# Four layers over pairs of graphs: own buffers for L0 and L2, fixed PSUM places and a new order of the steps

## What was changed

L0 and L2 get buffers of their own (ht_hi, ht_lo, h_l, gated, exp_adj, small). To make room, z lies in h_l, L0's logits and exponentials in gated, L0's relu rows in m_all, L2's in h_s, and the input tiles of L1 and L3 hold their residual sums in place of a_z; L3's output is stored from x3. Semaphores count by layer. A job has a fixed PSUM tile (PLACES) instead of the next of two; L0 and L2 keep tiles 0 and 1, L1 and L3 tiles 2 and 3. WALK is written anew.

```diff
+PLACES = {
+    0: "L2.T0 L2.S1 L2.hr1 L2.hs1 L0.I L0.mL0 L0.U0 L0.C0 L0.mR1 L0.U1 L2.I L2.S0 L2.hr0 L2.hs0",
+    1: "L2.C0 L2.hl1 L2.X1 L2.C1 L0.mR0 L0.H0 L0.T0 L0.mL1 L0.H1 L0.C1 L2.hl0 L2.X0",
+    2: "L1.I L1.Q L3.T L1.S0 L1.V L1.X0 L1.X1 L1.P0 L1.X2 L1.X3 L1.P1 L1.T L1.Y L3.S0 L3.S2 L3.X1 L3.P0",
+    3: "L3.X3 L3.P1 L1.K L3.Y L1.S1 L1.S2 L1.S3 L3.I L3.Q L3.K L3.V L3.S1 L3.X0 L3.S3 L3.X2",
+}
...
 WALK = """
-    -L2:C0.norm -L2:T0 -L1:Q.lo -L2:T0.relu -L3:P1.out -L2:T0.hi -L1:K -L3:T -L1:K.hi -L2:T0.lo -L1:Q.stack_hi
-    -L3:T.hi -L1:K.lo -L1:Q.stack_lo -L2:S1 -L3:T.lo -L2:hl1 -L2:S1.max -L2:S1.exp -L2:hl1.out -L3:Y -L1:V
-    -L3:Y.res -L1:K.stack_hi -L2:hr1 -L2:hr1.out -L2:S1.delta -L3:Y.stats -L1:K.stack_lo -L1:S0 -L3:Y.root
...
+    --L2:C0.norm --L2:T0 -L1:Q.lo --L2:T0.relu --L2:T0.hi ---L3:P1.out ---L3:T -L1:K --L2:T0.lo -L1:Q.stack_hi
+    --L2:S1 -L1:Q.stack_lo --L2:S1.max -L1:K.hi ---L3:T.hi -L1:K.stack_hi --L2:hl1 -L1:K.lo -L1:K.stack_lo L0:load
+    --L2:S1.exp ---L3:T.lo --L2:hl1.out L0:edges ---L3:Y ---L3:Y.res --L2:S1.delta -L1:S0 -L1:S0.add --L2:hr1
...
-        g_ht_hi = sb("g_ht_hi", [P, C, T], F16)
-        g_ht_lo = sb("g_ht_lo", [P, C, T], F16)
...
+            tiles = {n: sb(f"{kind}_{n}", shape, dt) for n, shape, dt in (
+                ("ht_hi", [P, C, T], F16), ("ht_lo", [P, C, T], F16), ("h_l", [P, 2, D + 1], F32),
+                ("gated", [P, 2, 2, P], F32), ("exp_adj", [P, 2, P], F32), ("small", [P, 64], F32))}
...
+            return {**tiles, "z": tiles["h_l"][:, :, 0:D]}
+
+        G = {kind: gnn_tiles(kind) for kind in ("L0", "L2")}
...
+            def tile_free(kind, job, turn, *sources):
...
+                before = ps.user_before(kind, job, turn)
+                jobs = [before] * (before is not None) + [(kind, source, turn) for source in sources]
+                for e in "VS":
+                    counts = [ps.read_by[e].until(k, j, t) for k, j, t in jobs
+                              if LAST_READ[k][j][0] == e]
+                    if counts:
+                        pe.wait_ge(ps.read_by[e].sem, ps.read_by[e].value(max(counts), turn))
...
                     if kind == "L0" and turn.from_on(1):
-                        act.wait_ge(att.evac("L1", "Y", turn.before()), att.evac_at("L1", "Y", turn.before()))
-                    if kind == "L2" and turn.from_on(2):
-                        act.wait_ge(att.evac("L3", "Y", turn), att.evac_at("L3", "Y", turn))
-                    normalise(g_z, g_small, x_out[kind], g_norm)
+
+                        act.wait_ge(a_norm["L1"].sem, a_norm["L1"].at("L1", "x", turn.before()))
+                    if kind == "L2" and turn.from_on(1):
+
+                        act.wait_ge(x3_stored.sem, x3_stored.at("L3", "x", turn.before()))
+                    normalise(g["z"], g["small"], x_out[kind], g_norm[kind])
```

More of the change, by code:

```diff
@@ L63 @@
 JOBS["L3"] = JOBS["L1"]
-LAG = {"L0": 0, "L1": 0, "L2": 1, "L3": 2}
+PLACES = {
[4 rows of a table added]
+}
+PLACE = {tuple(name.split(".")): n for n, names in PLACES.items() for name in names.split()}
+LAST_READ = {
[8 rows of a table added]
+}
+LAST_READ["L3"] = LAST_READ["L1"]
 VECTOR_LINKS = 32
 WALK = """
-    -L2:C0.norm -L2:T0 -L1:Q.lo -L2:T0.relu -L3:P1.out -L2:T0.hi -L1:K -L3:T -L1:K.hi -L2:T0.lo -L1:Q.stack_hi
-    -L3:T.hi -L1:K.lo -L1:Q.stack_lo -L2:S1 -L3:T.lo -L2:hl1 -L2:S1.max -L2:S1.exp -L2:hl1.out -L3:Y -L1:V
-    -L3:Y.res -L1:K.stack_hi -L2:hr1 -L2:hr1.out -L2:S1.delta -L3:Y.stats -L1:K.stack_lo -L1:S0 -L3:Y.root
[L79 to L96, removed]
@@ L108 @@
 MOST_BACK = max(back for _, back, _ in ORDER)
+WHERE = {(kind, step): (n, back) for n, (kind, back, step) in enumerate(ORDER)}
 LOOP_TURNS = 2
-LOOP_START = 3 + MOST_BACK + (PAIRS - 3 - MOST_BACK) % LOOP_TURNS
-TURNS = PAIRS + 2 + MOST_BACK
+LOOP_START = 1 + MOST_BACK + (PAIRS - 1 - MOST_BACK) % LOOP_TURNS
+TURNS = PAIRS + MOST_BACK
 class Turn:
@@ L120, in __init__, with before, index, last_before @@
         self.k, self.reg = k, reg
-    def before(self):
-        return Turn(self.k - 1, self.reg)
+    def before(self, n=1):
+        return Turn(self.k - n, self.reg)
     def from_on(self, k):
         return self.reg is not None or self.k >= k
-    def index(self, lag):
-        return self.k - lag if self.reg is None else self.reg + (self.k - lag)
+    def index(self):
+        return self.k if self.reg is None else self.reg + self.k
+def last_before(kind, step, turn, job):
+    n, back = WHERE[(kind, step)]
+    found = []
+    for other in ("L1", "L3"):
+        m, other_back = WHERE[(other, job)]
+        pairs_ago = other_back - back + (m > n)
+        found.append((-(pairs_ago + back - other_back), m, other, pairs_ago))
+    _, _, other, pairs_ago = max(found)
+    return other, turn.before(pairs_ago)
+def first_of(kind, *steps):
+    return min(steps, key=lambda step: WHERE[(kind, step)][::-1])
+def last_of(kind, *steps):
+    return max(steps, key=lambda step: WHERE[(kind, step)][::-1])
 class Counter:
     def __init__(self, events):
[L141 to L145, removed]
+        self.places = [(kind, event, WHERE[(kind, step)][0], WHERE[(kind, step)][1], amount)
+                       for kind, listed in events.items() for event, step, amount in listed]
     def per_turn(self):
@@ L150, in until, with value @@
     def until(self, kind, event, turn):
-        place, late = [(p, lt) for k, e, p, lt, _ in self.places if (k, e) == (kind, event)][0]
-        walked = turn.k + late - LAG[kind]
+        place, back = [(p, b) for k, e, p, b, _ in self.places if (k, e) == (kind, event)][0]
         total = 0
-        for _, _, other, other_late, amount in self.places:
-            pairs = walked - other_late + (other <= place)
+        for _, _, other, other_back, amount in self.places:
+            pairs = turn.k + back - other_back + (other <= place)
             total += amount * (pairs if turn.reg is not None else min(max(pairs, 0), PAIRS))
         return total
+    def value(self, count, turn):
+        return count if turn.reg is None else turn.reg * self.per_turn() + count
 class Signal(Counter):
@@ L166, in __init__ @@
         self.sem = sem
[L168 to L212, removed]
@@ new lines, in at, with __init__, tile, reader @@
+    def at(self, kind, event, turn):
+        return self.value(self.until(kind, event, turn), turn)
+class Tiles:
+    def __init__(self, full, read_by, tensors):
+        self.tensors = tensors
+        self.full = Signal(full, {kind: [(job, job, 1) for job in JOBS[kind]] for kind in JOBS})
+        self.read_by = {e: Signal(read_by[e], {kind: [(job, last[2:], 1) for job, last in LAST_READ[kind].items()
+                                                     if last[0] == e] for kind in JOBS}) for e in "VS"}
+        self.users = {n: sorted((WHERE[(k, j)][0], WHERE[(k, j)][1], k, j) for (k, j), p in PLACE.items() if p == n)
+                      for n in PLACES}
+    def tile(self, kind, job):
+        return self.tensors[PLACE[(kind, job)]]
+    def reader(self, kind, job):
+        return self.read_by[LAST_READ[kind][job][0]].sem
+    def user_before(self, kind, job, turn):
+        users = self.users[PLACE[(kind, job)]]
+        n = [(k, j) for _, _, k, j in users].index((kind, job))
+        for m in range(n - 1, n - 1 - (MOST_BACK + 2) * len(users), -1):
+            _, back, other, other_job = users[m % len(users)]
+            pair = turn.before(back - users[n][1] - m // len(users))
+            if turn.reg is not None or 0 <= pair.k < PAIRS:
+                return other, other_job, pair
+        return None
@@ new lines, in graph_stack_kernel, with last_scores @@
+        a_max = of_each(a_kinds, "max", {b: f"S{b}.max" for b in "0123"})
+        a_exp = of_each(a_kinds, "exp", {b: f"S{b}.exp" for b in "0123"})
+        a_xb = of_each(a_kinds, "xb", {"x": "xb"})
+        a_var = of_each(a_kinds, "var", {"x": "Y.stats"})
+        a_root = of_each(a_kinds, "root", {"x": "Y.root"})
+        a_shift = of_each(a_kinds, "shift", {"x": "Y.shift"})
+        a_norm = of_each(a_kinds, "norm", {"x": "Y.norm"})
+        def last_scores(kind):
+            return last_of(kind, *(f"S{b}.add" for b in range(4)))[0:2]
@@ L379, in steps_of, with filled @@
+        def filled(kind, job, turn, *readers):
+            counts = [ps.full.until(kind, job, turn)]
+            counts += [ps.full.until(k, j, t) for k, j, t in readers if t.from_on(0)]
+            return ps.full.sem, ps.full.value(max(counts), turn)
         def steps_of(turn):
@@ L382, in steps_of, with with_weights @@
             for kind, back, step in ORDER:
-                if turn.reg is not None or 0 <= turn.k - back - LAG[kind] < PAIRS:
+                if turn.reg is not None or 0 <= turn.k - back < PAIRS:
                     job, _, part = step.partition(".")
                     walk.append((kind, job, part, Turn(turn.k - back, turn.reg)))
-            return with_weights(walk) if turn.reg is None and turn.k == 0 else walk
```

(154 more changed lines are left out.)

384 lines of the change are left out of this document (190 added, 194 removed), and 8 rows, old and new, of the table LAST_READ.

## What the kernel has to compute

```python
x = _layernorm(x + _L0_gnn_ref(x, adj, ...))   # two rounds: gated attention on adj, layer norm, relu
x = _layernorm(x + _L1_gnn_ref(x, adj, adj, ...))   # 12-head attention, bias adj + adj
x = _layernorm(x + _L2_gnn_ref(x, adj, ...))   # two rounds: directed attention, layer norm, relu
x = _layernorm(x + _L3_gnn_ref(x, adj, ...))   # 12-head attention, bias adj

# L0, one round
u = u_left * adj_tri + u_left * diag_mask + u_right * swapaxes(adj_tri, 1, 2)
delta_exp_u = exp(u) * adj
attention = delta_exp_u / (sum(delta_exp_u, axis=2) + 1e-10)
h = relu(_layer_norm(matmul(attention, h @ W_lin.T + b_lin), ln_a, ln_b))

# L2, one round
a = softmax(einsum('bid,bjd->bij', h, h) / temper)
attn = a * adjacency_matrix / (sum(a * adjacency_matrix) + 1e-10)
ctx = (attn * upper) @ hl + diag(attn) * hs + (attn * lower) @ hr   # hl, hs, hr: projections of h
h = relu((ctx - mean) / sqrt(var + LN_EPS) * g + beta)

# L1 and L3
p = softmax(q @ k.T * scale + bias)        # 12 heads of 32
out = (p @ v) @ Wo.T + bo
```

## Where the time went without the edit

| what | before |
|---|---|
| device time, median of three runs | 3600.07 us |
| the profiled execution, span | 3608.2 us |
| TensorE busy | 3098.3 us (86%) |
| VectorE busy | 2593.7 us (72%) |
| ScalarE busy | 1637.1 us (45%) |
| GpSimd busy | 664.9 us (18%) |
| median landing of a copy into stack_q or stack_k | 2.0 us |

### Profiler output for the unedited kernel

The page is one execution under the profiler, slowest core; times in us unless marked ns, Lnnn a source line. Parts: engine busy times, 40 slices in busy tenths (PEclk is TensorE's granted clock), DMA queues, the critical chain, the costliest instruction groups (busy, mean ns, idle before and its releaser), DMA issues.

```text
span 3608.2 us, 73867 instructions
## 1 busy us (share of the span) xinstructions
PE 3098.3 (86%) x27392; PEld 2305.6 (64%) x27392; DVE 2593.7 (72%) x5398; ACT 1637.1 (45%) x3413; POOL 664.9 (18%) x654
## 2 busy tenths in 40 slices
PE   3589998998988989898998898899898898989964
PEld 2466666666666666666666666666666666666643
DVE  4368777777767867777876877777776886777763
ACT  3234445444445444444444544444444544444442
POOL 0122112211111211211211211211211221111110
PEclk7799999999999999999999999999999999999986
DMA  5011111111110111111111111111111111111110
GB/s 175 24 31 33 44 28 33 41 44 36 37 44 21 38 44 43 30 43 26 34 44 44 32 41 34 29 40 44 35 38 34 30 40 44 38 35 44 27 29 22
DMA packets 244259, 142.15 MB, mean 39 GB/s; under 512 B 29312, under 2 KB 243840, under 8 KB 243840
## 3 DMA queue, kind: packets, MB, share of 16 engines
q1 hardware_dynamic: 243840, 136.70, 14.6%
HBM read 48.50 MB, written 12.58 MB: 17 GB/s over the span
## 4 chain that ended last, share of the span: by engine, by line
issue 56%; PE 19%; POOL 10%; DVE 7%; SPq 3%; ACT 3%; DMA 1%; DVEq 1%; POOLq 0%; ACTq 0%
PE ps L503 15%; POOL g_small L1210 3%; SPq L475 2%; POOL x L1226 2%; PE ps L530 1%; POOL v_lo L1220 1%; POOL m_all L1214 1%; PE ps L618 1%; POOL masks L1189 1%; DVE g_small L967 1%; DMA stack_q<-weights_t 1%; POOL a_small L1210 1%; ACT g_z L722 1%; DVE sc L1080 1%; POOL logits L1196 1%
## 5 line engine op out<-in xcount | busy, mean ns | idle before, releaser
L503 PE MATMUL ps<-w_hi,g_ht_hi 128*128 128x384 f16 x1536 | 502.5, 327 | 22.0 <-DVE g_z L925 21.2
L799 ACT ACTIVATE sc<-sc,neg_max 128x128 f32<-128x128 f32 x1536 | 474.9, 391 | 69.4 <-DVE neg_max L1067 66.1
L503 PE MATMUL ps<-w_lo,g_ht_hi 128*128 128x384 f16 x1536 | 501.4, 326 | 0.0
L503 PE MATMUL ps<-w_hi,g_ht_lo 128*128 128x384 f16 x1536 | 501.3, 326 | 0.0
L503 PE MATMUL ps<-a_ht_lo,w_hi 128*128 128x256 f16 x1152 | 345.3, 300 | 17.1 <-issue 17.1
L503 PE MATMUL ps<-a_ht_hi,w_hi 128*128 128x256 f16 x1152 | 347.1, 301 | 5.8 <-DVE a_ht_lo L892 4.6
L503 PE MATMUL ps<-a_ht_hi,w_lo 128*128 128x256 f16 x1152 | 344.3, 299 | 0.0
L503 PE MATMUL ps<-g_ht_hi,w_hi 128*128 128x256 f16 x1152 | 316.2, 274 | 7.7 <-DVE g_ht_lo L899 5.7
L751 ACT ACTIVATE pt_hi<-ps 128x768 f16<-128x768 f32 x256 | 206.1, 805 | 249.1 <-PE ps L674 249.1
L503 PE MATMUL ps<-g_ht_lo,w_hi 128*128 128x256 f16 x1152 | 316.1, 274 | 0.0
L503 PE MATMUL ps<-g_ht_hi,w_lo 128*128 128x256 f16 x1152 | 316.1, 274 | 0.0
(11 more groups left out here) (147 smaller groups left out, 8018.1 us busy)
## 6 DMA issues: line engine op xcount, KB each, us to landing
stack_q<-qk_hi SPq DMA_DIRECT2D x512, 48.0 KB, 2.0
stack_k<-qk_hi SPq DMA_DIRECT2D x512, 48.0 KB, 2.0
adj<-adj SPq DMA_DIRECT2D x128, 128.0 KB, 2.3
x<-x SPq DMA_DIRECT2D x32, 384.0 KB, 4.3
stack_q<-qk_lo SPq DMA_DIRECT2D x256, 48.0 KB, 2.0
stack_k<-qk_lo SPq DMA_DIRECT2D x256, 48.0 KB, 2.0
out<-x SPq DMA_DIRECT2D x32, 384.0 KB, 4.7
adjt<-adj_t SPq DMA_DIRECT2D x32, 128.0 KB, 3.1
```

The lines of the kernel that those rows point to most:

```text
L503: mm = pe.matmul(tile, a(k), b(k), start=(k == 0 and n == 0), stop=(k == C - 1 and n == 2))
L799: e = act.activation(sc[:, b % 2, h, :], sc[:, b % 2, h, :], ACT.Exp, bias=neg_max[:, b, h:h + 1])
```

## Measured

New time over old: 1.0373, so slower.

The changed kernel takes 3732.91 us, the median of four runs (3729.52 to 3739.86), against 3596.94 us for the kernel before in the same series (3592.41 to 3601.82). The ratio is 1.0373 with a 95% interval of 1.0347 to 1.0399: slower by 136 us.

What follows compares the result with a forecast made beforehand. TensorE was taken to bound the kernel, so only waits could move: gains of 40 us in 32 turns, less 15 us for L2's I and L1's S0, gave 3600 - 25 = 3575 us, range 3520 to 3625.

Steps and rivals of the forecast that it cites:

- The price of S0's wait: L1's S0 behind K's low half: 15 us taken back, together with L2's I standing closer to L1's Y.
- the strongest way to the other side: Two projections go between K's low half and S0; S0 waits 1.5 us in 32 turns, gains halve: 3628 us.
- Separate buffers do not shorten this chain: C0 to T0, both layers: same matmul jobs between, vector work hardly changed, so T0's 4.0 us a turn stays.
- the other half of the 15 us: L2's I stands one projection closer to L1's Y; 15 us taken back for this and S0 together.
- The small gains: Shorter waits at P jobs, hl0 and the load of x: 16 + 9 + 8 = 33 us in 26 turns, 40 in 32.
- The P jobs: L3's P0 gets more jobs between it and X1; about two thirds of the P jobs' 24.7 us goes, 16 us.
- the wait for the load of x: The load is issued earlier and used later; all of its 7.9 us goes, counted as 8 us.
- the wait of L2's hl0 for C1's tile: L2's S0 moves ahead of L0's C1, L3's X1 between C1 and hl0; half of 18.2 us goes, 9 us.

## Looking back

### Why the prediction was wrong

The forecast was 3575 us, 25 us faster, with a range of 3520 to 3625; the kernel took 3733. The main cause of the outcome is one wait. L1's first score job S0 was moved ahead of two projections, and stood 5.0 us a turn waiting for the stacked copies of Q and K, which SyncE issues one by one: 24 copies, 16.6 us. With eight of the 24 issued by ScalarE and nothing else altered, the wait fell to 2.1 us and the changed kernel took 3586 us instead of 3733; with only S0 moved ahead of those two projections, the kernel before waited 4.0 us a turn there and took 3790 us instead of 3595.

- **The price of S0's wait was the term that failed.** The sum took back 15 us for L2's I and for S0 standing closer to K, both together, and the strongest way to the other side put S0 at 1.5 us a turn, 48 us, and the time at 3628 us. S0 waited 5.0 us a turn, 160 us in 32 turns. The prediction saw the way from K's low half to S0 shrink from 12 us to 6, and gave no working for the 1.5. The chain starts earlier, at Q's high half, and its length is the issue: 0.6 to 0.8 us for each copy, 24 in a row. Before, S0 ran 1.7 us after the last issue and waited 1.1 us in 26 turns, so there was almost no slack, and the 5.8 us of two projections became 5.0 us of wait.
- **The clock made the wait dearer.** After the 5.2 us stall the granted clock was 0.50 (1.2 of 2.4 GHz), and the next projection's matmuls took 0.53 us instead of 0.33 for about 3 us. Against the kernel before it hardly shows: TensorE's busy time of a turn went from 95.7 to 96.4 us, and the kernel before had dips of its own (0.50 after a wait of L1's I). It shows where the wait is more than halved: with eight copies issued by ScalarE the busy time of a turn is 94.4 us, and 2.0 of the 4.9 us that a turn gained are busy time. The prediction had no term for it.
- **"Separate buffers do not shorten this chain": T0's wait, left at its price, halved.** It fell from 4.0 to 1.9 us a turn, about 67 us in 32 turns, with the stall at S0 and without it (1.9 us too with both projections put back ahead of S0). TensorE's jobs between C0 and T0 are the same, as the prediction said; what stands beside and ahead of the vector work is not. In L0: in the kernel before, GpSimd added L3's bias row to x for 1.8 us just when VectorE made the scale for T0, and that operation on two columns took 1.76 us in each of 26 turns; in the new order it takes 0.16 us, and L0's T0 waits 1.0 us instead of 2.6. In L2: in the old order the loop of two turns starts over just ahead of the step that makes the rows for T0, and ScalarE stood 1.88 us there in the turn shown below, with nothing that the profile shows it waiting for; T0 waited 3.1 to 3.7 us in those turns and 0.7 or 0.8 in the others, and at most 0.9 in the new order. Only these rows show both; no run moved the bias add or the loop's start alone.
- **L2's I, the other half of the 15 us, cost more too.** The bias add did not get out of the way. In the new order it runs beside the shift for L1's Y, on the way to L2's I: that operation takes 1.75 us in each of 26 turns, and took 0.15 in the kernel before, where no add ran beside it. L2's I, which did not wait before, waits 1.4 us a turn, 44 us in 32 turns. L1's I, at which the loop now starts over, went from 1.4 to 2.7 us. Here, too, rows alone show it.
- **The small gains came in part.** The P jobs waited 0.7 us a turn less and the wait for the load of x (0.3 us) went, as forecast; the wait of L2's hl0 for C1's tile, half of which was to go, rose from 0.7 to 0.8 us a turn. Counted by job, whatever a row names as the releaser, a turn has +5.0 us at S0, -2.6 at T0, +2.1 at the I jobs, -1.3 in the smaller waits and +0.6 of busy time, 3.8 us in all, 123 us in 32 turns. The other 13 of the 136 us lie outside the steady stretch and were not traced.
- **What the rest of the change is worth** shows in part where the wait at S0 is more than halved: 3586 us with own buffers, fixed places and the new order against 3588 us for the kernel before with the same split of the copies. Both ratios to the kernel before overlap (0.9982 and 0.9985). What the order would bring with no wait at S0 stays open. Two attempts to put S0 back moved the wait: with both projections ahead of S0 the kernel took 3686 us and waited 3.8 us a turn at X0; with S0's maximum and L0's I moved up as well it took 3793 us and waited 6.2 us at that I.

VectorE's operation and GpSimd's, as they stood in the kernel before (timelines of the two engines: start us, us, instruction):

```profile
1639.31 1.81 POOL L1226 TENSOR_TENSOR x<-x,row_L_bo 128x768 f32<-128x768 f32 x1
```

```profile
1639.38 1.76 DVE L967 TENSOR_TENSOR g_small<-g_small 128x2 f32<-128x2 f32 x1
```

The same operation in all steady turns, before and after (durations in ns: least, median, most):

```profile
L967 DVE TENSOR_TENSOR g_small<-g_small x26: 1752/1758/1781, 466.3 to 3143.0; 128x2 f32<-128x2 f32 x26
```

```profile
L1029 DVE TENSOR_TENSOR L_small<-L_small x25: 160/160/162, 494.9 to 3154.6; 128x2 f32<-128x2 f32 x25
```

The two end together, at 1641.1. The Trainium skill, SBUF — State Buffer, section "SBUF: two separate sides", says that VectorE and GpSimd share a pair of ports by an exclusive lock: of an operation of VectorE with two inputs in SBUF and one of GpSimd that reads there, the one that starts first holds the pair for its whole length and the other waits. This case's trace agrees (the add starts 0.07 us ahead; 1.76 us beside it, 0.16 us without it).

The same add in the new order, the shift for L1's Y beside it, and L2's I behind them (GpSimd, VectorE, TensorE):

```profile
1623.73 1.81 POOL L1299 TENSOR_TENSOR x<-x,row_L_bo 128x768 f32<-128x768 f32 x1
1623.81 1.75 DVE L1043 SCALAR_TENSOR_TENSOR a_small<-a_small 128x2 f32<-128x2 f32 x1 [0.18 <-POOL a_small L1283]
1627.12 0.85 PE L568 MATMUL ps<-ident,x 128*128 128x128 f32 x6 [1.42 <-ACT x L762]
```

The kernel before in a turn in which its loop starts over: ScalarE's rows for L2's T0, and T0:

```profile
1697.13 1.30 ACT L722 ACTIVATE g_z<-g_z,g_small 128x384 f32<-128x384 f32 x2 [1.88 <-issue]
1699.27 1.54 PE L530 MATMUL ps<-ident,g_z 128*128 128x128 f32 x6 [3.40 <-ACT g_z L722]
```

### What to carry to other kernels

When a job of TensorE is moved earlier, follow its operands back to the first step of their chain and add up the queue's issue times, not one transfer's landing: a chain that arrives just in time shows no wait in the profile (here 1.1 us in 26 turns) and has no slack either. If a queue is solid with issues, splitting them over a second issuing engine can give back what three reorderings here did not; the Trainium skill, Perfetto Trace Analysis, section "DMA Optimizations", says that balancing over the engines that can issue may help where generating descriptors is the limit. Here the split took 3733 us to 3586. An order made for one set of waits can break when one job is put back: move what follows it, and its PSUM place, with it. And when GpSimd's work is moved, look at what VectorE does beside it in the new place: here a collision left one chain and entered another.

### What the runs showed of the hardware that was not expected

- A copy of 48 KB between tiles of SBUF held SyncE's queue for 0.6 to 0.8 us, beside a landing of 2.0 us: 24 of them are a chain of 16.6 us. On ScalarE eight of them took 5.2 us, with no activation in 4.65 of them, and the changed kernel still gained 147 us by it.
- An operation of VectorE on two columns took 1.76 us, eleven times its 0.16, when GpSimd ran a 1.81 us add beside it, in 26 of 26 turns; in the new order another such operation took 1.75 us instead of 0.15 beside the same add.
- Where the loop of two turns starts over, ScalarE stood 1.88 us with nothing that the profile shows it waiting for, and in those turns L2's T0 waited 3.1 to 3.7 us instead of 0.7 or 0.8.
- The granted clock was 0.50 after 5.2 us without matmuls, and TensorE's first projection afterwards ran half of its matmuls at that level.
